# Selective-scan layers: fourth chunks through diagonals of B on TensorE, third chunks partly on GpSimd, six copies a run on ScalarE

## What was changed

In both layers every state takes its fourth chunk by the diagonal; before, 472 of 768 states took it scaled (by GpSimd for most, by ScalarE for the others). GpSimd scales the third chunk of every third state, which ScalarE did before. ScalarE also makes, in place of VectorE, the copies out of PSUM of dt (layer 1: every run; layer 3: even runs), of the inputs of even runs of layer 3, and of the last two chunks of dt x in all runs: six a run on average, without those ahead of run 0. The norm of layer 3's even runs is read at another place of ScalarE's order, and the gates of z later. Buffers of the fourth chunks are gone.

```diff
 def copier(r, name):
-    return "act" if name[0] == "z" or r >= 0 and not closes(r) and (name == "in" or r % 2) else "dve"
+    return "act" if name[0] == "z" or r >= 0 else "dve"
+
+def turned_by(r, t):
+    return "act" if r >= 0 or t < 2 else "dve"
+
+def third_by_pool(s):
+    return s % INPUTS == 1
...
-                    whole=lambda s: s % INPUTS != 1,
-                    by_pool=lambda s: s % INPUTS != 1 and (s // 32 % 2 == 0 or s % 32 >= 8 or s % INPUTS == 2),
...
-        def whole3(s):
-            return s % INPUTS != 1 and not (s // 64 % 2 and s % 64 >= 4 and s % 6 == 0)
...
                 def scan_input(q):
...
-                    scaled = TT if buf["whole"](s) else SCALED
-                    if j == 0 and buf["by_pool"](s):
-                        pe.wait_ge(ss["fourth_ready"], len([k for k in range(s + 1) if buf["by_pool"](k)]))
-                    if scaled == SCALED:
-                        nc.tensor.matmul(PS[:, bank, SCALED * P:T], buf["dtx"][r % 2][:, SCALED, j * P:(j + 1) * P],
-                                         buf["diagonal"][:, s // 2 % 2, s % 2, :], start=True, stop=True)
-                    for t in range(scaled):
+                    if j == 0 and third_by_pool(s):
+                        pe.wait_ge(ss["third_ready"], len([k for k in range(s + 1) if third_by_pool(k)]))
+                    nc.tensor.matmul(PS[:, bank, SCALED * P:T], buf["dtx"][r % 2][:, SCALED, j * P:(j + 1) * P],
+                                     buf["diagonal"][:, s // 2 % 2, s % 2, :], start=True, stop=True)
+                    for t in range(SCALED):
                         last = nc.tensor.transpose(PS[:, bank, t * P:(t + 1) * P],
                                                    buf["scaled"][s % INPUTS][t][:, j * P:(j + 1) * P], IDENT[:, :])
                     last.then_inc(ss["input_ready"], 1)
...
                 def scale_input(s, t):
...
-                    if t < scaled:
+                    mine_here = SCALED - 1 if third_by_pool(s) else SCALED
+                    if t < mine_here:
                         last = f(buf["scaled"][s % INPUTS][t], buf["dtx"][r % 2][:, t, :], ACT.Copy, scale=weight)
...
-                def fourth_chunk(s):
+                def third_chunk(s):
...
-                    g.tensor_tensor(buf["scaled"][s % INPUTS][SCALED], buf["dtx"][r % 2][:, SCALED, :],
-                                    buf["b"][r % 2][:, SCALED, n:n + 1].broadcast_to([P, DI]),
-                                    ALU.mult).then_inc(ss["fourth_ready"], 1)
+                    g.tensor_tensor(buf["scaled"][s % INPUTS][2], buf["dtx"][r % 2][:, 2, :],
+                                    buf["b"][r % 2][:, 2, n:n + 1].broadcast_to([P, DI]),
+                                    ALU.mult).then_inc(ss["third_ready"], 1)
```

More of the change, by code:

```diff
@@ L256, in pipe_steps1 @@
         if head:
+            (v if r < 0 else a).extend(f"dt{j}" for j in range(DC))
             a += ["softplus"]
-            v += [f"dt{j}" for j in range(DC)]
             g += ["product0", "product1"]
@@ L264, in pipe_steps1 @@
         if head:
-            a += ["bt", "dtx0", "dtx1"] + (["silu_z"] if 0 <= r and r % 2 == 0 else [])
-            v += ["dtx2", "dtx3"]
+            a += ["bt"] + [f"dtx{t}" for t in range(TT) if turned_by(r, t) == "act"]
+            a += ["silu_z"] if 0 <= r and r % 2 == 0 else []
+            v += [f"dtx{t}" for t in range(TT) if turned_by(r, t) == "dve"]
         for to, names in ((act, a), (dve, v), (pool, g)):
@@ L293, in pipe_steps3 @@
             a += ["z2", "z3"]
-        if normalises(r):
+        if normalises(r) and r % 2:
             a += ["var", "rstd"]
-        if normalises(r) and r % 2:
             v += ["normed"]
@@ L300, in pipe_steps3 @@
             to += ["in0"]
+        if closes(r):
+            a += ["var", "rstd"]
         if closes(r):
@@ L311, in pipe_steps3 @@
             to += [f"dt{j}" for j in range(DC)]
-            a += ["softplus", "bc", "bt", "dtx0", "dtx1"] + (["silu_z"] if run else [])
+            a += ["softplus", "bc", "bt"] + [f"dtx{t}" for t in range(TT) if turned_by(r, t) == "act"]
+            a += ["silu_z"] if run else []
             g += ["product0", "product1"]
@@ L511, in build @@
                     dtx=(region(WORK, 9216, TT, DI), region(WA, 2048, TT, DI)),
-                    whole=lambda s: s % INPUTS != 1,
-                    by_pool=lambda s: s % INPUTS != 1 and (s // 32 % 2 == 0 or s % 32 >= 8 or s % INPUTS == 2),
-                    scaled=[[region(WC, 6720 + 1536 * i + 512 * t, DI) for t in range(SCALED)] + fourth
-                            for i, fourth in enumerate(([A3.rearrange("p d j n -> p (d j n)")], [],
-                                                        [region(SPENT, 0, DI)]))],
+                    scaled=[[region(WC, 6720 + 1536 * i + 512 * t, DI) for t in range(SCALED)] for i in range(INPUTS)],
                     diagonal=region(WC, 14400, 2, 2, P),
@@ L542, in build @@
             dtx=(region(WORK, 9216, TT, DI), region(WA, 2048, TT, DI)),
-            whole=whole3, by_pool=whole3,
-            scaled=[[region(WORK, 11264 + o, DI) for o in (0, 512, 1024)] + [region(SPENT, T, DI)],
+            scaled=[[region(WORK, 11264 + o, DI) for o in (0, 512, 1024)],
                     [region(WORK, 11264 + o, DI) for o in (1536, 2048, 2560)],
-                    [region(WORK, 0, DI), region(WORK, 512, DI), region(WC, 13824, DI), region(WC, 14336, DI)]],
+                    [region(WORK, 0, DI), region(WORK, 512, DI), region(WC, 13824, DI)]],
             diagonal=region(WORK, 20992, 2, 2, P),
@@ L622, in build @@
             "scaled_ready",
-            "fourth_ready",
+            "third_ready",
             "input_ready",
@@ L905, in scaled_inputs @@
                     for t in range(TT):
-                        yield from turn(f"dtx{t}", [by("act" if t < 2 else "dve", f"dtx{t}")],
+                        yield from turn(f"dtx{t}", [by(turned_by(r, t), f"dtx{t}")],
                                         lambda: made("pool", f"product{t // 2}@{r}"),
@@ L959, in beside1 @@
                         for j in range(DC):
-                            yield from product(f"dt{j}", [by("dve", f"dt{j}")], [W1["dt"][0:32, j * P:(j + 1) * P]],
+                            yield from product(f"dt{j}", [by("dve" if r < 0 else "act", f"dt{j}")], [W1["dt"][0:32, j * P:(j + 1) * P]],
                                                [XDBL[0:32, :]], first(lambda: made("act", f"bc@{r}")))
@@ L1116, in scan_input @@
                         if n == 0:
-                            made("dve", f"dtx3@{r - 1}")
+                            made(turned_by(r - 1, TT - 1), f"dtx{TT - 1}@{r - 1}")
                         pe.wait_ge(ss["scaled_ready"], s + 1)
@@ L1530, in softplus @@
                         tables(SOFTPLUS)
-                    made("dve" if l == 1 else copier(r, "dt"), f"dt3@{r}")
+                    made(copier(r, "dt"), f"dt3@{r}")
                     dt = buf["dt"][(r + 1) % 2]
@@ L1537, in softplus, with steps_of @@
                         tables(EXP_LN)
+                def steps_of(r, plan, bank, done, bias):
+                    for j in range(DC):
+                        yield plan.read(f"dt{j}", 1)
+                        made("pe", f"dt{j}@{r}")
+                        if l == 1 and j == 0:
+                            act.wait_ge(ss["skip_added"], r + 1)
+                        f(buf["dt"][(r + 1) % 2][:, j, :], bank[f"dt{j}"], ACT.Identity,
+                          bias=vec(bias, j)).then_inc(done(f"dt{j}"), 1)
                 def scaled_inputs(r, plan, bank, done):
-                    for t in (0, 1):
+                    for t in range(TT):
+                        if turned_by(r, t) != "act":
+                            continue
                         yield plan.read(f"dtx{t}", 0 if l == 1 and r % 2 else 2)
@@ L1636, in beside1 @@
                         yield from low_rank()
+                    if head and r >= 0:
+                        yield from steps_of(r, plan, bank, done, "L1_cond_dt_proj_b")
                     if head:
@@ L1649, in beside1 @@
                         if 0 <= r and r % 2 == 0:
-                            yield from gate(r, Z1, plan.read("dtx1", 4), "z3", "silu_z", done, "dve")
+                            yield from gate(r, Z1, plan.read("dtx3", 4), "z3", "silu_z", done, "dve")
                 def beside3(r):
@@ L1681, in beside3 @@
                             yield from copy(f"in{j}", XS3[:, j, :])
+                            if closes(r) and j == 0:
+                                yield from deviation(r, plan, bank["var"], done)
+                    elif closes(r):
+                        yield from deviation(r, plan, bank["var"], done)
                     if closes(r):
@@ L1700, in beside3 @@
                         if copier(r, "dt") == "act":
[L1701 to L1705, removed]
```

(42 more changed lines are left out.)

## The computation

```python
# layer 3; layer 1 has the same step, with its own projections and 32 states
xs, z = jnp.split(h @ in_w, 2, axis=-1)
xs = jax.nn.silu(xs)
proj = xs @ xproj_w
dt = jax.nn.softplus(proj[..., :D_INNER] + dt_bias)
Bm = proj[..., D_INNER:D_INNER + D_STATE]
Cm = proj[..., D_INNER + D_STATE:]
A = -jnp.exp(A_log)
def step(hst, ins):
    dt_t, B_t, C_t, x_t = ins
    dA = jnp.exp(dt_t[:, :, None] * A)
    hst = hst * dA + (dt_t * x_t)[:, :, None] * B_t[:, None, :]
    y_t = jnp.einsum('bds,bs->bd', hst, C_t)
    return (hst, y_t)
y = scan(...) + xs * Dskip
return y * jax.nn.silu(z) @ out_w
```

## The kernel as it stood

| | |
|---|---|
| time, median of 3 runs | 4471.24 us (4469.1 to 4474.29) |
| span of the profiled execution | 4464.4 us |
| PE busy | 4236.0 us (95%) |
| VectorE busy | 4058.5 us (91%) |
| ScalarE busy | 3957.0 us (89%) |
| GpSimd busy | 3820.7 us (86%) |
| chain that ended last | ACT 41%, PE 41%, DVE 11%, issue 5%, POOL 3% |
| GpSimd, product with C (L2711) | 768 of 3.88 us |
| GpSimd, fourth chunk (L2691) | mean 1.05 to 1.06 us |

### Profiler output for the unedited kernel

One profiled execution on the slowest core, in us unless ns is written; L12 is line 12 of the kernel. 1 busy time (PEld: TensorE's weight loads), 2 busy tenths in 40 slices (PEclk: granted clock), 3 DMA queues, 4 the chain that ended last, 5 costly groups with the idle time before them and its releaser, 6 DMA issues.

```text
span 4464.4 us, 80916 instructions
## 1 busy us (share of the span) xinstructions
PE 4236.0 (95%) x31358; PEld 3462.9 (78%) x31358; DVE 4058.5 (91%) x3943; ACT 3957.0 (89%) x6190; POOL 3820.7 (86%) x1533
## 2 busy tenths in 40 slices
PE   9999899899899998989999999999999999999998
PEld 6458788788778874468888888888888888888887
DVE  6669999899999976669999999999999999999997
ACT  4569999999999964579999999999999999999995
POOL 3349999899899973359999999999999999999996
PEclk8999999999999999999999999999999999999999
DMA  4012122121121221032232422422422422323221
GB/s 167 1 28 67 59 64 65 53 64 66 53 64 62 68 72 41 1 59 72 88 72 84 83 66 78 83 72 81 83 75 70 82 81 90 67 76 68 73 82 40
DMA packets 241389, 303.33 MB, mean 68 GB/s; under 512 B 116448, under 2 KB 175712, under 8 KB 241008
## 3 DMA queue, kind: packets, MB, share of 16 engines
q1 hardware_dynamic: 241008, 298.15, 24.3%
HBM read 289.84 MB, written 8.26 MB: 67 GB/s over the span
## 4 chain that ended last, share of the span: by engine, by line
ACT 41%; PE 41%; DVE 11%; issue 5%; POOL 3%; DMA 0%; SPq 0%; DVEq 0%; POOLq 0%; ACTq 0%
PE psum L1147 11%; ACT weights_c L1767 10%; PE psum L1131 10%; PE psum L858 9%; ACT work L1788 8%; ACT work L1767 7%; ACT weights_c L1788 6%; DVE work L2287 5%; PE psum L1259 5%; DVE weights_c L2287 3%; ACT L1478 2%; PE psum L1128 2%; ACT modulation L1767 2%; POOL work L2711 1%; PE psum L1342 1%
## 5 line engine op out<-in xcount | busy, mean ns | idle before, releaser
L2711 POOL TENSOR_TENSOR work<-work,weights_a 128x2048 f32<-128x2048 f32 x512 | 1980.9, 3881 | 39.3 <-DVE work L2287 36.8
L2287 DVE TENSOR_TENSOR_SCAN work<-weights_c,psum 128x512 f32<-128x512 f32 x1316 | 1507.3, 1203 | 54.8 <-PE psum L1131 42.7
L1147 PE MATMUL psum<-ident,work 128*128 128x128 f32 x8192 | 1236.7, 274 | 12.3 <-POOL work L2711 11.9
L2711 POOL TENSOR_TENSOR weights_c<-weights_c,weights_a 128x2048 f32<-128x2048 f32 x256 | 991.2, 3881 | 14.4 <-DVE weights_c L2287 13.1
L1131 PE MATMUL psum<-ident,work 128*128 128x128 f32 x5464 | 950.8, 276 | 39.6 <-DVE weights_c L2287 13.6
L1147 PEld LDWEIGHTS psum<-ident,work 128*128 128x128 f32 x8192 | 968.5, 142 | 17.8 <-POOL work L2711 17.5
L1767 ACT ACTIVATE work<-work,decay 128x504 f32<-128x504 f32 x1172 | 816.6, 708 | 45.3 <-DVE weights_c L2287 23.4
L1131 PEld LDWEIGHTS psum<-ident,work 128*128 128x128 f32 x5464 | 661.1, 142 | 232.6 <-issue 134.5
L1131 PE MATMUL psum<-ident,weights_c 128*128 128x128 f32 x4432 | 781.4, 277 | 47.1 <-DVE work L2287 29.5
L2287 DVE TENSOR_TENSOR_SCAN weights_c<-work,psum 128x512 f32<-128x512 f32 x586 | 677.8, 1203 | 27.6 <-PE psum L1131 21.2
L2287 DVE TENSOR_TENSOR_SCAN work<-work,psum 128x512 f32<-128x512 f32 x586 | 676.2, 1202 | 21.2 <-PE psum L1131 18.4
(11 more groups left out here) (233 smaller groups left out, 6221.2 us busy)
## 6 DMA issues: line engine op xcount, KB each, us to landing
weights_a<-c_rows SPq DMA_DIRECT2D x384, 512.0 KB, 3.7
work<-b_diagonals SPq DMA_DIRECT2D x240, 128.0 KB, 2.5
weights_c<-b_diagonals SPq DMA_DIRECT2D x112, 128.0 KB, 2.5
b_diagonals<-weights_c SPq DMA_DIRECT2D x1, 4096.0 KB, 18.1
weights_c<-in_L_cond_fwd_in_w SPq DMA_DIRECT2D x8, 512.0 KB, 5.5
weights_c<-in_L_cond_fwd_xproj_w SPq DMA_DIRECT2D x4, 1024.0 KB, 6.9
weights_c<-in_L_cond_bwd_in_w SPq DMA_DIRECT2D x8, 512.0 KB, 5.4
weights_c<-in_L_cond_bwd_xproj_w SPq DMA_DIRECT2D x4, 1024.0 KB, 6.9
```

Of the source, the lines that this page charges most:

```text
L1147: last = nc.tensor.matmul(PS[:, i, k * P:(k + 1) * P], flat[:, at:at + P], IDENT[:, :], start=begins and k == 0, stop=ends and k == DC - 1 ...
L2287: v.tensor_tensor_scan(buf["ring"][s % RING][:, along, j], buf["decay"][q % DECAYS[l]][:, along], PS[:, 4 + q % LOOKAHEAD, along], 0.0, AL ...
L2711: g.tensor_tensor(state, state, row.unsqueeze(2).broadcast_to([P, T, DC]), ALU.mult).then_inc(ss["prod_ready"], 1)
```

## Expected

The prediction took VectorE to bound layer 1 and TensorE to become the bound in layer 3. It summed 4471 - 28 + 32 = 4475 us, 8 times in 10 between 4420 and 4530 us.

## Measured

Change in run time: +1.2%.

The changed kernel takes 4528.52 us (median of 4 runs, 4524.69 to 4530.26) and the kernel before, measured beside it, 4470.17 us: a ratio of 1.0122, 95% interval 1.0110 to 1.0134 (the two medians alone give 1.0131, inside that interval). By the medians it is slower by 58 us. The profiled execution spans 4522.9 us, against 4464.4 us.

The account below looks back on a forecast made before the run.

Parts of the forecast that it names:

- The direction with the larger chance: Whole kernel: slower by over 0.2%, chance 0.42, against 0.38 for faster by over 0.2% and 0.20 for within 0.2%.
- A diagonal costs TensorE 0.44 us a state, 472 states have a new one: Scans of layers 1 and 3: 4 x 0.11 us per added diagonal, 171 states in layer 1, 301 in layer 3.
- the slack swallows three quarters of 132 us: Layer 3: TensorE's idle time absorbs about three quarters of the diagonals' 132 us; 32 us come through, VectorE's relief worth nothing.
- 75 us there cost nothing: Layer 1: 171 new diagonals add 75 us to TensorE, which has room for them.
- six copies fewer a run give back 28 us: Layer 1, bound by VectorE: 3.5 us a run less copying, about 28 us over eight runs.
- ScalarE and GpSimd stay off the path: Layers 1 and 3: ScalarE gains copies but stays below VectorE, GpSimd gets freer; neither sets the end, no time counted.
- the forecast's own 0.58 us: Copies moved off VectorE: each takes 0.58 us on ScalarE, and VectorE's were estimated at the same.
- +32 - 28: Sum of terms: 32 us added by layer 3's diagonals, 28 us given back by VectorE's relief in layer 1.

## Looking back

### Why the time lay inside the range, and which steps failed

The time was forecast as 4475 us in a range of 4420 to 4530 us; it is 4528.5 us, 1.5 us inside the upper end. The direction with the larger chance was slower. The sum was wrong in most of its terms.

The main cause of the 58 us is TensorE's time for the diagonals. A state whose fourth chunk is scaled beforehand costs TensorE 16 transposes; with the diagonal, four of them become matmuls of two passes, and a step goes from 0.87 to 0.98 us. With this part of the change alone the kernel took 84.5 us more than before (4549.6 against 4465.1 us); with the diagonal matmul of the changed kernel made a one-pass transpose, which leaves B out of that chunk, it took 4391.0 in place of 4528.5 us. Below, "six runs" of a layer are six of its eight, timed between ScalarE's copies of their finished sums, and all runs of the experiments stand beside 4465.1 us for the kernel before.

1. *A diagonal costs TensorE 0.44 us a state, 472 states have a new one.* Right: the changed trace has a diagonal at every step and steps 0.98 to 0.99 us apart; with one pass they are 0.87 us apart.
2. *TensorE becomes the bound in layer 3, and the slack swallows three quarters of 132 us.* The mechanism was right, the term too small: 32 us forecast. With the diagonals alone six runs of layer 3 took 1931.5 in place of 1874.1 us, 9.6 us a run; over eight runs, as an estimate, 77 us of the 132 us, 58%. In the changed kernel the scans waited 182.5 us for TensorE's transposes, before 93.3 us; after one dense product of 0.86 us between two steps a scan stood still for 0.50 us. That it is such bursts that an average load of 96% hides is read from this one place and not shown.
3. *In layer 1 TensorE has room, so that 75 us there cost nothing.* Nearly right for the kernel before: six runs of layer 1 took 4.7 us more with the diagonals alone (1012.5 against 1007.8 us). It does not hold for the changed kernel. There TensorE leads in layer 1 with 96% (674.2 of 700 us), and with the diagonals made one-pass transposes six runs took 980.6 in place of 1007.5 us.
4. *Layer 1 is bound by VectorE, and six copies fewer a run give back 28 us.* This step failed. Six runs of layer 1 took 1007.8 us before and 1007.5 us after. With nothing of the change but the copies, and the new places of the norm and the gates beside them, they took 1008.4 us, and the kernel 13 us more (4478.6 us). VectorE's 95% led ScalarE's 94% and GpSimd's 92% by too little: with the copies moved, VectorE went to 93% and ScalarE to 95%. The term was also counted over eight runs, where seven of each layer have moved copies (VectorE's instructions fell from 3943 to 3859, by 84): by the forecast's own 0.58 us that is 24 us.
5. *ScalarE and GpSimd stay off the path, so that the third chunks on GpSimd are worth nothing.* This step failed too, to the good side. With the third chunks back on ScalarE the kernel took 4562.2 us: GpSimd's 256 chunks save about 34 us, although TensorE leads in both layers. In the profiled executions six runs of layer 3 are 28.6 us shorter with them and six of layer 1 7.8 us.

Put one after the other, the runs give 84.5 us for the diagonals, 12.6 us for the copies on top of them and -33.7 us for the third chunks on top of both. These three add up to 63.4 us by the way they are formed, and so are no check of each other: 63.4 us is the changed kernel's 4528.5 us less the 4465.1 us of the kernel before in the experiments, and 58.4 us is the same less the 4470.2 us beside its own runs. What is measured twice is the price of the copies, 12.6 us with the diagonals and 13.4 us without. The sum of the forecast was +32 - 28. Its error in layer 3 was partly made up for by the third chunks, which the forecast had at nothing, so that it was luck and not the forecast's reasons that kept the time inside the range.

Why ScalarE's load counts although TensorE leads can be seen in part. With the third chunks on ScalarE TensorE waited 38.8 us for ScalarE's scalings and the scans 28 us for its decays; with them on GpSimd it was 20.0 us and 11 us. The share of ScalarE in the chain of waits was 32% and 21%. That the two engines take turns in holding up the scan, because each can only be a few steps ahead of it, is argued from this and not shown.

### What to carry to other kernels

Where several engines are almost equally busy (here 92% to 95% in one layer, 96% to 97% in the other), the busy shares do not tell which relief pays. VectorE stood highest in both layers, and 84 copies fewer gave nothing; 256 scalings fewer on ScalarE gave about 34 us, although TensorE led by then. Price a move of work on the engine that receives it, and count on nothing for the relieved engine that no run shows. A multiplication that is folded into an fp32 transpose as a diagonal matmul is not free: it takes a second pass, here 0.11 us a chunk. Two parts of a change can have opposite signs, and a kernel with one of them alone tells which one to keep.

### What the runs showed of the hardware

- The records of fp32 transposes of 128x128 last 273 ns in the median, but successive steps of eight start 0.87 us apart, 0.109 us for each. The Trainium skill, TensorE: Matmul & The Clock Gate, Part 4: PE-mode transpose, gives about 390 ns for a 128x128 transpose in bf16 in isolation and about 275 ns in one kernel's context. The records of fp32 ones here, 273 ns, come out near the second figure. What a stream of them costs is read from the starts.
- An fp32 matmul with a 128x128 operand has two records and adds 0.11 us to a step against a transpose of the same chunk, measured by exchanging the two: 0.98 to 0.99 us against 0.87 us. Of the time that this adds or takes away on TensorE about 41% came through in both directions: 84.5 us of 472 x 0.44 = 208 us, and 137.5 us of 768 x 0.44 = 338 us. Two cases, of which one also moves work on GpSimd and ScalarE, make no rule of this share.
- Scans of 1.20 us in the records start 1.11 us apart, and ScalarE's scalings and decays of 0.71 us 0.61 us apart. An idle time shorter than the difference, 0.09 or 0.10 us, does not show between such records. So busy shares can overstate how full an engine is, each by its own amount, and the order of engines at 94% to 97% can't safely be read from them. ScalarE in layer 3 of the changed kernel:

```profile
3005.03 0.71 ACT L1783 ACTIVATE weights_c<-work,decay 128x504 f32<-128x504 f32 x1
...
3005.64 0.71 ACT L1800 ACTIVATE work<-weights_a,work 128x512 f32<-128x512 f32 x1
...
3006.25 0.71 ACT L1783 ACTIVATE weights_c<-work,decay 128x504 f32<-128x504 f32 x1
```
